# Second layer's attention scores: from two steps per VectorE operation to four

## What was changed

Each VectorE operation takes four steps (1,024 elements): the products of four steps go into one of two pairs of banks, two steps to a bank, and the relations of four steps into one of two banks of their own. TensorE waits for the products of the four before last. VectorE does addition, the sum by head of the four before, product, and then two mixing turns. There are 16 slots, freed by fours. The tile `alpha` is placed later, which makes room.

```diff
--- before.py
+++ after.py
@@ -3218,8 +3218,8 @@
 
 
     nc, a = core.nc, core.a
-    SLOTS, PAIR_BANKS, HELD = 14, 3, 3
-    PAIRS = STEPS // 2
+    SLOTS, HELD = 16, 3
+    PAIRS, FOURS = STEPS // 2, STEPS // 4
     PARTS = 3
     dim = D // heads
     with Phase(nc, name) as ph:
@@ -3233,7 +3233,7 @@
         near_in, kind_in = [ph.sem(f"near_in{k}") for k in range(HELD)], [ph.sem(f"kind_in{k}") for k in range(HELD)]
         const, scaled, numbered, apart, halved, which_set, chain_sem = (ph.sem(n) for n in ("const", "scaled", "numbered", "apart", "halved", "which_set", "chain"))
         expanded, shifted, multiplied, scored = (ph.sem(n) for n in ("expanded", "shifted", "multiplied", "scored"))
-        banks = [ph.ps_pair(f"pair{k}") for k in range(PAIR_BANKS)]
+        banks, rel_banks = [ph.ps_pair(f"four{k}") for k in range(2)], [ph.ps(f"relation{k}") for k in range(2)]
         count, first = len(late.steps), next(t for t in late.steps if t >= late.EARLY)
         twice, late_set = ph.sb("twice", [W, count]), ph.sem("late_set")
         halves = table.rearrange("n (k d) -> (n k) d", k=2)
@@ -3284,15 +3284,21 @@
                     kinds(2 * turn // GROUP + 1)
                 mix.act_turn(act, turn)
 
-        def keys(pair):
-            k = 2 * pair % SLOTS
-            return rows[:, k:k + 2, 0:D]
+        def keys(first, steps):
+            k = first % SLOTS
+            return rows[:, k:k + steps, 0:D]
+
+        def asked(four):
+            return banks[four % 2][:].rearrange("p b (k d) -> p (b k) d", k=2)
+
+        def relations(four):
+            return rel_banks[four % 2][:, 0:4 * dim].rearrange("p (k d) -> p k d", k=4)
 
         def heads_of(ap):
             return ap.rearrange("p k (h d) -> p k h d", h=heads)
 
         def over_heads(ap):
-            return ap.unsqueeze(2).to_broadcast([W, 2, heads, dim])
+            return ap.unsqueeze(2).to_broadcast([W, 4, heads, dim])
 
         @block.gpsimd
         def _(pool):
@@ -3300,7 +3306,7 @@
             for s in range(STEPS):
                 k = s % SLOTS
                 if s >= SLOTS:
-                    pool.wait_ge(scored, (s - SLOTS) // 2 + 1)
+                    pool.wait_ge(scored, (s - SLOTS) // 4 + 1)
                     if s - SLOTS not in late.index:
                         pool.wait_ge(stashed[k], 16 * late.stashes(SLOTS, k, s))
                 if s in late.index:
@@ -3318,20 +3324,19 @@
                 if k == 0:
                     pe.wait_ge(near_in[g % HELD], 16 * (g // HELD + 1))
                     pe.wait_ge(which_set, g + 1)
-                pair = s // 2
-                if s % 2 == 0 and pair >= PAIR_BANKS:
-                    pe.wait_ge(multiplied, pair - PAIR_BANKS + 1)
+                if s % 4 == 0 and s >= 8:
+                    pe.wait_ge(multiplied, s // 4 - 1)
                 if k == 1 and g + 1 < GROUPS:
                     tiles.load(g + 1)
                 tile = tiles.at(s)
                 for i in range(PARTS):
-                    nc.tensor.matmul(banks[pair % PAIR_BANKS][:, s % 2, 0:D], near[:, g % HELD, k * W:(k + 1) * W],
+                    nc.tensor.matmul(asked(s // 4)[:, s % 4, :], near[:, g % HELD, k * W:(k + 1) * W],
                                      query[:, i, bass.ds(tile, 1), :].rearrange("p o d -> p (o d)"), start=i == 0, stop=i == PARTS - 1)
-                there = banks[pair % PAIR_BANKS][:, s % 2, D:D + dim]
+                there = relations(s // 4)[:, s % 4, :]
                 nc.tensor.matmul(there, which[:, g % HELD, k * W:(k + 1) * W], stacked[:], start=True, stop=False)
                 nc.tensor.matmul(there, which[0:64, g % HELD, k * W:(k + 1) * W], relparts[0:64, 2, :], start=False, stop=True).then_inc(expanded, 1)
                 if s % 2:
-                    mix.pe_turn(pe, pair)
+                    mix.pe_turn(pe, s // 2)
 
         @block.vector
         def _(v):
@@ -3355,23 +3360,25 @@
             link(nc.vector.tensor_copy(stacked[64:128, :], relparts[64:128, 1, :]))
             nc.vector.tensor_copy(relparts[:, 2, :], rel[:]).then_inc(scaled, 1)
             mix.dve_begin(v)
-            for turn in range(PAIRS + 2):
-                if turn < PAIRS:
-                    for k in (2 * turn, 2 * turn + 1):
-                        v.wait_ge(gathered[k % SLOTS], 16 * (k // SLOTS + 1))
-                    v.wait_ge(expanded, 2 * (turn + 1))
-                    nc.vector.tensor_tensor(heads_of(keys(turn)), heads_of(keys(turn)), over_heads(banks[turn % PAIR_BANKS][:, :, D:D + dim]), ALU.add).then_inc(shifted, 1)
-                if 1 <= turn < PAIRS + 1:
-                    pair = turn - 1
-                    v.wait_ge(shifted, pair + 1)
-                    nc.vector.tensor_tensor(keys(pair), keys(pair), banks[pair % PAIR_BANKS][:, :, 0:D], ALU.mult).then_inc(multiplied, 1)
-                if 2 <= turn:
-                    pair = turn - 2
-                    v.wait_ge(multiplied, pair + 1)
-                    nc.vector.tensor_reduce(scores[:, :, 2 * pair:2 * pair + 2].rearrange("p h k -> p k h"), heads_of(keys(pair)), AX.X, ALU.add).then_inc(scored, 1)
-                if turn < PAIRS:
+            def score(four):
+                v.wait_ge(multiplied, four + 1)
+                there = scores[:, :, 4 * four:4 * four + 4].rearrange("p h k -> p k h")
+                nc.vector.tensor_reduce(there, heads_of(keys(4 * four, 4)), AX.X, ALU.add).then_inc(scored, 1)
+
+            for four in range(FOURS):
+                for s in range(4 * four, 4 * four + 4):
+                    v.wait_ge(gathered[s % SLOTS], 16 * (s // SLOTS + 1))
+                v.wait_ge(expanded, 4 * (four + 1))
+                there = heads_of(keys(4 * four, 4))
+                nc.vector.tensor_tensor(there, there, over_heads(relations(four)), ALU.add).then_inc(shifted, 1)
+                if four:
+                    score(four - 1)
+                v.wait_ge(shifted, four + 1)
+                nc.vector.tensor_tensor(keys(4 * four, 4), keys(4 * four, 4), asked(four), ALU.mult).then_inc(multiplied, 1)
+                for turn in (2 * four, 2 * four + 1):
                     mix.dve_turn(v, turn)
-            v.wait_ge(scored, PAIRS)
+            score(FOURS - 1)
+            v.wait_ge(scored, FOURS)
 
 
 def segment_softmax(core, name, scores, factor, alpha, heads, gather):
@@ -3915,13 +3922,13 @@
     table, kept = core.table("keyval1", N, 2 * D), core.table("kept1", STEPS * W, D)
     values = table[:, D:2 * D]
     with Phase(nc, "g1") as whole:
-        alpha, late = whole.sb("alpha", [W, STEPS, heads]), Late(whole)
+        late = Late(whole)
         scores, early_in = whole.sb("scores", [W, heads, STEPS]), whole.sem("early_in")
         with Phase(nc, "g1q") as scope:
             parts = scope.sb("parts", [P, 3, NT, D], BF16)
             gnn1_front(core, table, parts)
             edge_scores(core, "g1_sc", table, kept, parts, "L1_gnn_rel_w", 0.2, scores, heads, late)
-        space, total = whole.sb("own", [W, NT, D]), whole.sb("total", [P, NT, D + heads])
+        alpha, space, total = whole.sb("alpha", [W, STEPS, heads]), whole.sb("own", [W, NT, D]), whole.sb("total", [P, NT, D + heads])
         own = space[0:P]
         early = space[:].rearrange("p t d -> p (t d)")[:, 0:late.EARLY * (D + heads)].rearrange("p (k c) -> p k c", c=D + heads)
         halves = table.rearrange("n (k d) -> (n k) d", k=2)
```

## The program it belongs to

```python
keys, values = (x @ Wk + bk)[src], (x @ Wv + bv)[src]       # a row of 512 per edge
query = (x @ Wq + bq)[dst]                                   # scaled before it gets here
shifted = keys + factor * rel_w[edge_type][:, None, :]       # 4 heads of 64
scores[edge, head] = (shifted * query).sum(-1)               # then a softmax by dst
```

## The kernel as it stood

| | before |
|---|---|
| time, median of 3 (us) | 5260.08 (5254.39 to 5262.33) |
| span of the profiled execution (us) | 5259.0 |
| first and last gather of the stage start (us) | 1622.7 and 2248.2 |
| addition, product, sum by head of 512 elements (us each) | 0.684, 0.680, 0.680 |
| VectorE, 125x640 and 125x1280 operations of the mixing (us) | 0.825 and 1.492 |
| 1750 to 1820 us: VectorE busy (us), DMA share | 51.10 of 70, 0.97 |
| 2030 to 2100 us: VectorE busy (us), DMA share | 61.83 of 70, 0.93 |
| 1680 to 2240 us, idle before the addition (us) | 81.8, of it on TensorE 42.2, on gathers 19.5 |
| the same, GpSimd idle before a gather (us) | 164.3, of it issue 86.6, on sums by head 55.7, on stores 21.9 |

### Its profile

How to read it: one execution, slowest core, us unless ns; L and a number is a source line. 1 busy time by engine, 2 the same in 40 slices (tenths; PEclk the granted TensorE clock), 3 DMA queues, 4 the chain that set the end, 5 groups by cost and what they waited for, 6 DMA issues and landing times. The chain is left out here.

```text
span 5259.0 us, 71021 instructions
## 1 busy us (share of the span) xinstructions
PE 4051.7 (77%) x18769; PEld 3020.6 (57%) x18769; DVE 2955.1 (56%) x7078; ACT 2117.2 (40%) x5005; POOL 2644.6 (50%) x2715
## 2 busy tenths in 40 slices
PE   1599996868976777749859668777599998888774
PEld 1357775756854544426648545555277765577663
DVE  5526546731037788867771366787522225688853
ACT  0356553543223433439733244443333334344221
POOL 1377775511204666749835367775200005777544
PEclk9799998988987867669969889888699999999877
DMA  5344446830125999948432344444100003333434
GB/s 171 117 154 153 156 153 201 253 125 17 37 66 152 322 313 305 306 139 257 142 110 72 100 122 127 128 128 94 50 1 0 0 2 113 102 102 101 106 107 127
DMA packets 449549, 687.84 MB, mean 131 GB/s; under 512 B 70658, under 2 KB 329992, under 8 KB 448801
## 3 DMA queue, kind: packets, MB, share of 16 engines
q0 software_dynamic: 115872, 335.54, 21.4%
q1 hardware_dynamic: 312355, 326.77, 20.1%
q10 hardware_dynamic: 20978, 21.42, 1.3%
HBM read 484.46 MB, written 199.87 MB: 130 GB/s over the span
## 5 line engine op out<-in xcount | busy, mean ns | idle before, releaser
L684 POOL DMA_INDIRECT m_rows<-support,edge x440 | 446.4, 1015 | 766.5 <-POOLq L129 632.6
L3978 POOL DMA_INDIRECT g_sp_rows<-h,src_at x440 | 444.2, 1010 | 143.5 <-issue 104.5
L2075 POOL DMA_INDIRECT messages<-m_rows,place_at x440 | 429.6, 976 | 157.9 <-issue 86.8
L3309 POOL DMA_INDIRECT g_sc_rows<-keyval,src_at x399 | 386.3, 968 | 170.3 <-issue 89.4
L3328 PE MATMUL g_sc_pair<-g1q_parts,g_sc_near 125*128 x1320 | 292.2, 344 | 121.7 <-DVE g_sc_rows L3367 95.2
L4027 PE MATMUL g_sp_bank<-g_sp_rows,g_sp_same 128*125 128x264 f32 x880 | 283.5, 435 | 107.7 <-DVE g_total L4176 104.8
L1102 ACT ACTIVATE f_hid<-f_h,f_shift,f_scale 128x375 f32<-128x375 f32 (+1 forms) x320 | 195.4, 611 | 291.5 <-PE f_h L1039 286.0
L1243 DVE SCALAR_TENSOR_TENSOR x<-f_y,f_comb,x 125x256 f32 x200 | 96.7, 483 | 381.3 <-PE f_y L1060 381.2
L705 PE MATMUL m_half<-m_rows,m_marks 128*125 128x256 f32 x880 | 231.9, 400 | 61.5 <-ACT m_marks L711 29.2
L743 DVE TENSOR_TENSOR g_total<-g_total,m_half 125x256 f32 x440 | 184.7, 420 | 123.0 <-PE m_half L705 99.6
L809 PE MATMUL g_sums_bank<-g_sums_rows,g_sums_marks 128*125 128x256 f32 x880 | 205.5, 390 | 60.3 <-ACT g_sums_marks L800 60.0
(11 more groups left out here) (771 smaller groups left out, 10619.6 us busy)
## 6 DMA issues: line engine op xcount, KB each, us to landing
g_sums_rows<-messages SPq DMA_DIRECT2D x110, 520.0 KB, 4.0
kept<-g_sc_rows SPq DMA_DIRECT2D x399, 128.0 KB
g_sp_rows<-kept SPq DMA_DIRECT2D x399, 128.0 KB
answer_rows<-zero ACTq DMA_DIRECT2D x1, 14592.0 KB, 64.6
m_local_in<-local_rows SPq DMA_DIRECT2D x55, 252.0 KB
near_rows<-m_near SPq DMA_DIRECT2D x55, 252.0 KB
g_sp_near<-near_rows SPq DMA_DIRECT2D x55, 252.0 KB
g_sc_near<-near_rows SPq DMA_DIRECT2D x55, 250.0 KB
```

Source lines behind the costliest of these rows:

```text
L684: nc.gpsimd.indirect_dma_start(self.rows[:, k, :], None, self.table, bass.IndirectOffsetOnAxis(ap=core.far_at[:, s:s + 1], axis=0)).then_i ...
L2075: nc.gpsimd.indirect_dma_start(core.messages, bass.IndirectOffsetOnAxis(ap=core.place_at[:, s:s + 1], axis=0), self.rows[:, k, :], None).t ...
L3309: nc.gpsimd.indirect_dma_start(rows[:, k, :], None, table, bass.IndirectOffsetOnAxis(ap=core.src_at[:, s:s + 1], axis=0)).then_inc(gathere ...
L3978: nc.gpsimd.indirect_dma_start(self.rows[:, k, :], None, self.table, bass.IndirectOffsetOnAxis(ap=core.src_at[:, s:s + 1], axis=0)).then_i ...
```

## Timing with the edit

New time over old: 1.0366, so slower.

The changed kernel takes 5449.51 us (median of 4, 5449.32 to 5452.35) against 5261.2 us of the kernel before: a ratio of 1.0366, 95% interval [1.0351, 1.038], about 188 us slower. The direction was forecast, the size was not: the measured time lies 84.5 us above the upper end of the range.

A forecast was written before the change was run, and what follows sets the result against it. DMA was taken to set the pace in the stage's first half, with VectorE 0.88 busy in the second. Largest keys +12, context +42, read loops +15, less 13 gain, make +56 us: 5316 us, range 5258 to 5365.

The forecast's parts named there:

- 12 us for the turns that seek the largest keys: Turns 10 to 34: a four-step cycle takes 6.2 us against 5.2, over 12 cycles +12 us.
- That the engines would alternate: Mixing turns woven into the stage: VectorE's two turns after a four's products make TensorE and VectorE alternate where they overlapped.
- How much of TensorE's work falls into the chain: Largest-keys cycle: 3.4 us VectorE, 0.7 mixing, one projection and two TensorE steps, 6.2 us in all.
- TensorE's speed: TensorE in the stage: a step takes 0.60 us, a context projection 2 x 0.42 us.
- The context term, +42 us: Turns 49 to 73: two projections and two subtractions join the chain, 8.5 to 9.5 us a cycle, 12 cycles, +42 us.
- The read loops: The five read loops lose about 3 us each, +15 us.
- the gain of 13 us: Second half of the stage, VectorE 0.88 busy: may gain 10 to 15 us from fewer VectorE starts; 13 taken back.
- The saving per operation: VectorE in the stage: 1,024 elements need 1.14 us, not 1.22; 0.24 us per four steps, 26 us in all.
- The rival, that 16 slots absorb the alternation: Stage: 16 row slots keep most cycles under 5.7 us, VectorE's saving shows, 5240 us; chance of faster 0.15.

## Afterwards

### Why the prediction was right in direction and wrong in size

The main cause of the measured 188 us is the order of VectorE's stream. The change puts two mixing turns behind the product of four steps, and TensorE's next mixing turns wait for them while the next addition waits for TensorE's four steps, so the two engines alternate. With nothing but those two turns moved ahead of the product, the changed kernel took 5248.8 us against 5253.27 us of the kernel before, ratio 0.9987 with interval [0.9976, 0.9999]. The forecast was 5316 us: it had the mechanism and mis-sized it in all three parts of the stage. It added 12 us for the turns that seek the largest keys, 42 for the context turns and a net 2 for the read loops; measured were 54.0, 66.3 and 68.6.

- **That the engines would alternate: right.** VectorE's idle time before the addition on TensorE's relations went from 42.2 to 248.7 us, and DMA's share in the largest-keys turns fell from 0.98 to 0.59. Grouping the mixing turns two at a time in the kernel before, with its two-step operations, cost 91 us by itself (5344.57 us in one run).
- **How much of TensorE's work falls into the chain: wrong, and the step that failed.** The prediction took the wait of TensorE's even mixing turn, in the middle of four steps, for VectorE's odd turn as the binding one, and put one projection and two steps into the cycle: 6.2 us. But TensorE's odd turn, behind the fourth step, waits just as much for VectorE's even turn, which stands behind the product. So both projections and all four steps lie between the product and the next addition. Four steps of the largest-keys turns took 9.55 us (5.05 before). With only VectorE's even turn moved ahead, which leaves the dependency that was priced there, they took 6.88 us, the three parts lost 61 instead of 189 us, and the kernel took 5308.76 us in one run. That is close to the forecast of 5316 us, but for another kernel, and partly by luck: its parts lost 21.9, 13.5 and 25.7 us where 12, 42 and 2 had been put.
- **TensorE's speed: wrong.** A step was priced at 0.60 us, from rows at the upper clock level of 2.4 GHz. With TensorE idle 3.9 us in every 10, the granted clock in the largest-keys turns fell from 0.91 to 0.57, near the lower level (1.2 GHz), and a step took 0.98 us. A projection of 256 columns was priced as two products of 0.42 us; it is four, and took 1.10 to 1.14 us at the upper level and 2.04 us at the lower. With the gaps filled by products that nobody reads the clock was 0.90, four steps took 7.90 us and the kernel 5405.91 us. The Trainium skill says in "TensorE: Matmul & The Clock Gate", section "What's actually happening", that the throttled state is the default and that activity releases it; the traces agree, 0.57 with the gaps empty and 0.90 with them filled.
- **The context term, +42 us, was the nearest at +66.3.** Its estimate counted both projections and the round by ScalarE, though not all four steps and not the lower clock: 8.5 to 9.5 us for four steps against 11.33 measured.
- **The read loops: +15 less 13, and measured +68.6 us.** In microseconds this is half of the whole miss. They were priced at 3 us a loop without a worked-out cycle. Their mixing turns bind in the same way: TensorE's projections there waited 39.3 us for VectorE's scaling of the queries (9.3 before), and one cycle took 10.01 us with VectorE idle for 6.02. Moving both VectorE turns ahead brought them from 364.4 back to 293.7 us. Of the gain of 13 us put against them 2 came even then (293.7 against 295.8 before).
- **Where VectorE's saving went.** The saving per operation was right: starts 1.13 to 1.14 us apart instead of twice 0.61. Without the alternation, four-step operations left the read turns at 293.7 against 295.8 us. VectorE's busy time from 1911 to 2207 us fell from 258.9 to 251.1 us, and DMA's share stayed at 0.93 to 0.94. The whole came within 0.1% of the kernel before. The Trainium skill says in "Perfetto Trace Analysis", section "Optimizing Scalar/DVE Operations", that grouping into larger operations can improve throughput if the engine is saturated. The traces fit it so far as they go, since VectorE was never full: it was busy 51 of 70 us in the first half and 0.87 of the time in the second, and almost nothing came of the larger operations.
- **The rival, that 16 slots absorb the alternation: wrong.** Slots cover a delay that is made up later. Here every four steps in a row came late, and GpSimd's wait for slots rose from 55.7 to 254.3 us.

Left open: how much of the loss in the read turns is the clock (0.69 before, 0.60 after), since gaps were filled only in the other turns. The kernel with only the even turn moved and the kernel before with grouped turns were each run once. Three sets of banks with four-step operations were not tried.

### What to carry to other kernels

When the unit of one engine's work is doubled, look at everything else woven into its stream: a small operation that used to stand between two short ones now stands behind a long one, and whoever waits for it waits for the long one too. Write down, for each wait between two engines, what stands ahead of the producer in its own stream, in both directions and for each parity; if two such waits close a ring within one unit, the engines alternate and the cycle is the sum of both. Such a ring can be mended by moving the small operations: here the move of two calls, and nothing else, was worth some 190 us (191.5 us in the three parts).

### What the runs showed of the hardware

Extra work can shorten a chain. 520 products of 256 columns whose results nobody reads, put on TensorE where it stood waiting, made the kernel 44 us faster (37 us in the three parts), as the granted clock in those turns rose (0.57 to 0.90 in the largest-keys turns) and the products behind the gap ran in 0.59 us a step instead of 0.98. It stays a poor cure: the reordering that removed the gaps gained some 190 us.

How much TensorE waited did not tell here which level it got. In the largest-keys turns of the kernel before it waited for VectorE's mixing 19 times, 12.0 of 60.6 us and at most 1.6 us at a time, at a granted clock of 0.91. With only the even turn moved it waited 12 times, 14.1 of 82.5 us and at most 2.2 us at a time, and the granted clock was 0.56.
